# Eight adjoining rows of one batch in each partition, one spreading matmul for a chunk, and negated scores in an attention kernel on eight cores

## The diff under test

A chunk is now 16 batches over 128 partitions, and a partition holds 8 adjoining rows of one batch. A load or a store moves 4 of the 8 rows, so the 128 pieces of 4 KB of one transfer lie 8 KB apart. One value for each partition replaces one for each group: the top, the sum of weights, the slot. Chunks 0 and 1 have one spreading matmul and one bank; chunks 2 and 3 have two banks. Scores are kept negated, so that the exponential takes the top as its bias and the subtraction on VectorE is gone. The two masks are cast and turned apart, the second one behind the first dot products.

```diff
-    rows_of = "(k g b) (j r) d -> k (b j) g r d"
-    clicked_v = clicked.rearrange(rows_of, g=GROUPS, b=BATCHES, r=ROWS)
+    rows_of = "(k b) (j r) d -> k (b j) r d"
+    clicked_v = clicked.rearrange(rows_of, b=BATCHES, r=PAIRS)
...
+WIDE_BANK = ((0, 0), (1, 1), (2, 3), (0, 1))
...
-                for g in range(GROUPS):
-                    half = slice(g * ROWS, (g + 1) * ROWS)
-                    sp.dma_start(clicked_sb[k][:, half, :], clicked_v[k][:, g]).then_inc(clicked_in[k][g], 16)
+                for h in range(HALVES):
+                    rows = half_of(h)
+                    sp.dma_start(clicked_sb[k][:, rows, :], clicked_v[k][:, rows, :]).then_inc(clicked_in[k][h], 16)
...
-                    sp.dma_start(out_v[k][:, g], out_sb[k][:, half, :]).then_inc(stored, 16)
+                    sp.dma_start(out_v[k][:, half_of(h), :], out_sb[k][:, half_of(h), :]).then_inc(stored, 16)
...
-            nc.vector.memset(slot_of[:], 0.0).then_inc(slots_zeroed, 1)
-            for k in range(CHUNKS):
-                nc.vector.memset(row_top[k][:], 0.0).then_inc(tops_zeroed, 1)
...
-            for g in range(GROUPS):
-                nc.vector.tensor_copy(slot_of[:, g, g * BATCHES:(g + 1) * BATCHES], batch_of[:]).then_inc(slot_of_ready, 1)
...
-            for m in range(2):
-                nc.vector.tensor_tensor(masks_q[:, m], ...
+            cast_mask(0)
             dve.wait_ge(v_h_ready, 1)
...
-                        out=product[k][:, i, :], in0=clicked_sb[k][:, i, :], in1=v_h_ps, scale=1.0, scalar=0.0,
+                        out=product[k][:, i, :], in0=clicked_sb[k][:, i, :], in1=v_h_ps, scale=-1.0, scalar=0.0,
...
-                    op0=ALU.add, op1=ALU.min).then_inc(h_masked, 1)
+                    op0=ALU.subtract, op1=ALU.max).then_inc(h_masked, 1)
...
-            def below_top(k):
-                dve.wait_ge(top_kept, k + 1)
-                nc.vector.tensor_tensor(by_group(exponent[k][:]), by_group(s_hm[k][:]),
-                                        over_rows(top_wide[k][:, 0:GROUPS]), ALU.subtract).then_inc(exponents, 1)
...
-                wide = [P, GROUPS, ROWS, SMALL]
-                nc.vector.tensor_tensor(
-                    weights[k][:, :, 0:SMALL].rearrange("p (g r) s -> p g r s", g=GROUPS),
-                    by_group(terms[k][:]).unsqueeze(3).to_broadcast(wide),
-                    slot_of[:].unsqueeze(2).to_broadcast(wide), ALU.mult).then_inc(weights_ready, 1)
+                wide = [P, PAIRS, BATCHES]
+                nc.vector.tensor_tensor(weights[k][:, :, 0:BATCHES], terms[k][:].unsqueeze(2).to_broadcast(wide),
+                                        slot_of[:].unsqueeze(1).to_broadcast(wide), ALU.mult).then_inc(weights_ready, 1)
...
             clicked_dots(0, 0, None)
+            cast_mask(1)
...
-            dve.wait_ge(masks_ready, 2)
+            dve.wait_ge(floor_ready, 1)
...
-                for g in range(GROUPS):
-                    if GROUPS * k + g >= WIDE_BANKS:
-                        rows_taken, rows = taken(k - WIDE_BANKS // GROUPS, g)
+                for h in range(len(set(WIDE_BANK[k]))):
+                    if k == LAST:
+
+                        rows_taken, rows = taken(h, HALVES - 1)
                         pe.wait_ge(rows_taken, rows)
-                    nc.tensor.matmul(wide_of(k, g), spread_to[:, g, :], user[k][:], start=True,
+                    nc.tensor.matmul(wide_of(k, h), spread_to[:], user[k][:], start=True,
                                      stop=True).then_inc(users_ready, 1)
...
-                act.wait_ge(exponents, k + 1)
-                nc.scalar.activation(terms[k][:], exponent[k][:], ACT.Exp).then_inc(terms_found, 1)
+                act.wait_ge(top_kept, k + 1)
+                nc.scalar.activation(terms[k][:], s_hm[k][:], ACT.Exp, scale=-1.0,
+                                     bias=top_wide[k][:, 0:1]).then_inc(terms_found, 1)
```

More of the change, by code:

```diff
@@ L15 @@
 PAIRS = 8
-GROUPS = 2
-ROWS = PAIRS // GROUPS
-BATCHES = 8
+HALVES = 2
+ROWS = PAIRS // HALVES
+BATCHES = 16
 SPAN = P // BATCHES
@@ L50, in candidate_attention_kernel @@
     KT = HID // P
-    CHUNKS = B // (GROUPS * BATCHES)
-    MASK_ROWS = B // 2
+    CHUNKS = B // BATCHES
     SLOTS = CHUNKS * PAIRS
-    SMALL = GROUPS * BATCHES
     STRIP = 32
     STRIPS = P // STRIP
-    WIDE_BANKS = 4
-    assert H == C == SPAN * ROWS and D == 256 and MASK_ROWS == 4 * CHUNKS * GROUPS
+    MASK_ROWS = B // 2
+    MASK_PARTS = MASK_ROWS // CHUNKS
+    assert H == C == SPAN * PAIRS and D == 256 and B == CHUNKS * BATCHES
     assert CHUNKS == len(POOLED_CLICKED) == len(POOLED_CAND)
@@ L66, in count @@
         return sum(len(rows) for rows in pooled[:k])
-    rows_of = "(k g b) (j r) d -> k (b j) g r d"
-    clicked_v = clicked.rearrange(rows_of, g=GROUPS, b=BATCHES, r=ROWS)
-    cand_v = cand.rearrange(rows_of, g=GROUPS, b=BATCHES, r=ROWS)
-    out_v = out.rearrange(rows_of, g=GROUPS, b=BATCHES, r=ROWS)
+    rows_of = "(k b) (j r) d -> k (b j) r d"
+    clicked_v = clicked.rearrange(rows_of, b=BATCHES, r=PAIRS)
+    cand_v = cand.rearrange(rows_of, b=BATCHES, r=PAIRS)
+    out_v = out.rearrange(rows_of, b=BATCHES, r=PAIRS)
     w1_v = w1.rearrange("(p t) n -> p t n", t=KT)
@@ L89, in candidate_attention_kernel @@
         out_sb = per_chunk("out", [P, PAIRS, D])
-        ones = sb("ones", [P, SMALL * SPAN])
+        ones = sb("ones", [P, P])
         ident = sb("ident", [P, P])
-        from_batch = sb("from_batch", [P, BATCHES])
-        batch_of = sb("batch_of", [P, BATCHES])
+        from_slot = sb("from_slot", [P, BATCHES])
         from_own = sb("from_own", [P, P])
         same_batch = sb("same_batch", [P, P])
-        slot_of = sb("slot_of", [P, GROUPS, SMALL])
+        slot_of = sb("slot_of", [P, BATCHES])
         user_of = sb("user_of", [P, STRIP])
-        spread_to = sb("spread_to", [P, GROUPS, P])
-        mask_quarter = sb("mask_quarter", [MASK_ROWS, 4], BF16)
-        mask_group = sb("mask_group", [MASK_ROWS, CHUNKS * GROUPS], BF16)
+        spread_to = sb("spread_to", [P, P])
+        mask_part = sb("mask_part", [MASK_ROWS, MASK_PARTS], BF16)
+        mask_chunk = sb("mask_chunk", [MASK_ROWS, CHUNKS], BF16)
         warm = sb("warm", [1, 1])
@@ L114, in candidate_attention_kernel @@
         masks_u8 = sb("masks_u8", [MASK_ROWS, 2 * P], U8)
-        masks_q = sb("masks_q", [MASK_ROWS, 2, 4, P], BF16)
-        cap = sb("cap", [P, SLOTS])
+        masks_q = sb("masks_q", [MASK_ROWS, 2, MASK_PARTS, P], BF16)
+        floor = sb("floor", [P, SLOTS])
         keep = sb("keep", [P, SLOTS])
@@ L122, in candidate_attention_kernel @@
         s_hm = per_chunk("s_hm", [P, PAIRS])
-        row_top = per_chunk("row_top", [P, BLOCK])
+        row_top = per_chunk("row_top", [P, 1])
         row_top_turned = per_chunk("row_top_turned", [P, BLOCK])
-        top = per_chunk("top", [P, GROUPS])
+        top = per_chunk("top", [P, BLOCK // SPAN])
         s_c = per_chunk("s_c", [P, PAIRS])
         top_wide = per_chunk("top_wide", [P, BLOCK])
-        exponent = per_chunk("exponent", [P, PAIRS])
         terms = per_chunk("terms", [P, PAIRS])
         weights = per_chunk("weights", [P, PAIRS, STRIP])
-        batch_sum = per_chunk("batch_sum", [P, GROUPS])
+        batch_sum = per_chunk("batch_sum", [P, 1])
         user = per_chunk("user", [P, D])
@@ L148, in candidate_attention_kernel, with wide_of, half_of @@
         user_ps = ps("user_ps")
[L149 to L158, removed]
+        wide_ps = [ps(f"wide_ps{n}") for n in range(4)]
+        def wide_of(k, h):
+            return wide_ps[WIDE_BANK[k][h]][:, 0:D]
+        def half_of(h):
+            return slice(h * ROWS, (h + 1) * ROWS)
         bias_ps = wide_ps[2][:, 0:KT + 1]
[L161 to L165, removed]
+        masks_ps = [wide_ps[3][:, m * SLOTS:(m + 1) * SLOTS] for m in range(2)]
+        clicked_in = [[sem(f"clicked_in{k}_{n}") for n in range(HALVES)] for k in range(CHUNKS)]
+        cand_in = [[sem(f"cand_in{k}_{n}") for n in range(HALVES)] for k in range(CHUNKS)]
         w1_in = sem("w1_in")
@@ L173, in candidate_attention_kernel @@
         ident_ready = sem("ident_ready")
-        from_batch_ready = sem("from_batch_ready")
-        batch_of_ready = sem("batch_of_ready")
-        slots_zeroed = sem("slots_zeroed")
+        from_slot_ready = sem("from_slot_ready")
         slot_of_ready = sem("slot_of_ready")
@@ L193, in candidate_attention_kernel @@
         bias_ready = sem("bias_ready")
+        mask_parts_ready = sem("mask_parts_ready")
         masks_cast = sem("masks_cast")
         masks_turned = sem("masks_turned")
-        masks_ready = sem("masks_ready")
+        floor_ready = sem("floor_ready")
+        keep_ready = sem("keep_ready")
         h_multiplied = sem("h_multiplied")
@@ L206, in candidate_attention_kernel @@
         top_found = sem("top_found")
-        exponents = sem("exponents")
         top_kept = sem("top_kept")
@@ L233, in candidate_attention_kernel, with taken, spread @@
```

(143 more changed lines are left out.)

3 lines of the change are left out of this document (removed).

## The program it belongs to

```python
v_c = W1[:, :d].T @ w2
v_h = W1[:, d:].T @ w2
bias = jnp.dot(w2, b1) + b2[0]
scores = einsum('bcd,d->bc', cand, v_c)[:, :, None] + einsum('bhd,d->bh', clicked, v_h)[:, None, :] + bias
scores = where(mask_hist[:, None, :], scores, finfo.min)
weights = where(mask_cand[:, :, None], softmax(scores, axis=-1), 0.0)
user_vector = einsum('bch,bhd->bcd', weights, clicked)     # (512, 64, 256), float32
```

## The kernel as it stood

| | |
|---|---|
| time, median of 3 runs (lowest to highest) | 48.11 us (46.81 to 48.36) |
| profiled execution: its own time | 46.56 us |
| span of its slowest core (of all cores) | 44.8 us (43.5 to 44.8) |
| busy: PE, DVE, ACT, POOL | 27.6, 29.0, 23.5, 20.8 us |
| read, written from DRAM by the core | 8.92 MB, 4.19 MB |
| share of 16 DMA engines taken by the queue of loads and stores | 86.5% |

### Its profile

The page is one execution under the profiler, slowest core; times in us unless marked ns, Lnnn a source line. Parts: engine busy times, 40 slices in busy tenths (PEclk is TensorE's granted clock), DMA queues, the critical chain, the costliest instruction groups (busy, mean ns, idle before and its releaser), DMA issues. The chain is left out here.

```text
span 44.8 us, 793 instructions; the slowest of 8 cores (43.5 to 44.8 us)
## 1 busy us (share of the span) xinstructions
PE 27.6 (62%) x196; PEld 22.6 (50%) x196; DVE 29.0 (65%) x153; ACT 23.5 (52%) x84; POOL 20.8 (46%) x51
## 2 busy tenths in 40 slices
PE   0999002999999999599619939079998540000000
PEld 0997002787999993499119823077993510000000
DVE  2000006999969969999789999599999939200000
ACT  0480000030887437627299779989979988500000
POOL 4830000009999089078977597594396420000000
PEclk9999999999999999999999999965589999965555
DMA  0058998999999989999999999989997979999710
GB/s 0 0 121 261 264 219 290 322 296 344 300 311 336 337 318 278 263 311 362 388 333 384 358 322 315 369 256 384 413 424 326 417 285 391 388 355 351 296 59 4
DMA packets 3798, 13.16 MB, mean 294 GB/s; under 512 B 594, under 2 KB 594, under 8 KB 3794
## 3 DMA queue, kind: packets, MB, share of 16 engines
q1 hardware_dynamic: 3600, 13.11, 86.5%
q10 hardware_dynamic: 194, 0.01, 0.3%
HBM read 8.92 MB, written 4.19 MB: 293 GB/s over the span
## 5 line engine op out<-in xcount | busy, mean ns | idle before, releaser
L299 POOL TENSOR_TENSOR pool_product<-clicked,v_h 128x256 f32<-128x256 f32 x12 | 8.9, 764 | 9.4 <-ACT v_h L651 7.5
L680 ACT ACTIVATE out<-wide_ps,scale 128x256 f32<-128x256 f32 x24 | 9.8, 470 | 0.5 <-DVE scale L470 0.4
L557 PE MATMUL wide_ps<-ones 128*128 128x128 f32 x54 | 8.3, 323 | 1.2 <-POOL ones L278 1.2
L399 DVE CUSTOM_DVE_ANT_0 cand<-cand,v_c_ps 128x256 f32<-128x256 f32 x23 | 8.9, 400 | 0.0
L557 PEld LDWEIGHTS wide_ps<-ones 128*128 128x128 f32 x54 | 7.8, 233 | 1.2 <-POOL ones L278 1.2
L390 DVE CUSTOM_DVE_ANT_0 product<-clicked,v_h_ps 128x256 bf16<-128x256 f32 x20 | 7.7, 407 | 0.5 <-ACT keep L658 0.4
L613 PE MATMUL wide_ps<-user,spread_to 128*128 128x256 f32 x16 | 5.5, 472 | 3.9 <-ACT user L668 3.9
L305 POOL TENSOR_TENSOR cand<-cand,v_c 128x256 f32<-128x256 f32 x9 | 6.4, 734 | 1.4 <-DMA cand<-in_cand_dram 1.4
L613 PEld LDWEIGHTS wide_ps<-user,spread_to 128*128 128x128 f32 x16 | 3.2, 222 | 6.2 <-ACT user L668 5.8
L641 ACT ACTIVATE product<-pool_product 128x256 bf16<-128x256 f32 x12 | 5.0, 417 | 1.7 <-POOL pool_product L299 1.7
L619 PEld LDWEIGHTS user_ps<-ones 128*128 128x128 f32 x36 | 5.4, 224 | 0.3
(11 more groups left out here) (58 smaller groups left out, 37.7 us busy)
## 6 DMA issues: line engine op xcount, KB each, us to landing
clicked<-in_clicked_dram SPq DMA_DIRECT2D x8, 512.0 KB, 12.3
cand<-in_cand_dram SPq DMA_DIRECT2D x8, 512.0 KB, 17.5
out_dram<-out SPq DMA_DIRECT2D x8, 512.0 KB, 5.0
w_sb<-in_w_dram SPq DMA_DIRECT2D x1, 512.0 KB, 6.1
vectors_sb<-in_vectors_dram ACTq DMA_DIRECT2D x1, 2.0 KB, 6.3
masks_u<-in_masks_dram ACTq DMA_DIRECT2D x1, 8.0 KB, 6.6
bias_terms<-in_b_dram ACTq DMA_DIRECT2D x1, 0.0 KB
```

The costliest lines, as they stand in the source:

```text
L299: nc.gpsimd.tensor_tensor(pool_product[k][:, n, :], clicked_sb[k][:, i, :], v_h[:], ALU.mult).then_inc(h_multiplied, 1)
L399: last = nc.vector.tensor_tensor_reduce(out=cand_sb[k][:, i, :], in0=cand_sb[k][:, i, :], in1=v_c_ps, scale=1.0, scalar=0.0, op0=ALU.mult, ...
L557: nc.tensor.matmul(wide_ps[0][:, 0:P], ones[:, 0:P], ones[:, 0:P], start=True, stop=True)
L680: nc.scalar.activation(out_sb[k][:, i, :], wide_of(k, i // ROWS), ACT.Copy, scale=scale[k][:, i:i + 1]).then_inc(users_taken, 1)
```

## A guess before measuring

Taken as bound by transfers: stores issued earlier bring about half a microsecond, perhaps one, so the span falls from 44.8 to about 44.2 us; forecast 47.3 us, between 46.0 and 48.6 us. No sum from span to forecast was given.

## Timing with the edit

New time over old: 1.108, so slower.

The changed kernel took 52.33 us (median of 5 runs, 51.77 to 52.52) beside 47.49 us for the kernel before in the same rounds (46.81 to 48.36): the ratio is 1.108, with a 95% interval from 1.088 to 1.128. It is slower. The profiled execution took 52.36 us; its slowest core, core 4, has a span of 50.6 us, and all eight have 48.5 to 50.6 us.

The account below looks back on a forecast made before the run.

Parts of the forecast that it names:

- What bounds the kernel: Whole kernel: transfers bind it; sixteen DMA engines busy seven to nine tenths from the fourth slice, no load waiting for work.
- The same bytes in the same pieces of 4 KB, so the same rate: Loads and stores: the change moves the same bytes in the same 4 KB pieces; queue time before was 38.8 us.
- The spacing of the pieces: Transfers: pieces 8 KB apart might lower the rate by a twentieth, adding nearly 2 us, to about 50 us.
- The work saved on VectorE: VectorE: 0.3 to 0.4 us less of each chunk's work, and 0.5 to 1 us at the start; little reaches the end directly.
- The subtraction under the top: VectorE, each of four chunks: the change removes this subtraction, 0.167 us each.
- Placing the weights: VectorE: about half of the 0.451 us that this step takes would go.
- One mask cast: VectorE at the start: a cast of 0.672 us moves from ahead of the first dot products to behind them.
- Stores issued earlier: Store queue: stores start about 0.5 us earlier, fill slices at seven tenths near the end, and bring about 0.5 us, perhaps one.
- The backlog at the end: After the last store is issued: 5.2 us of queue, about 1.9 MB, between three and four stores of 0.52 MB.
- Loads alone: Queue rate: some 300 to 340 GB/s without stores, against 384 to 424 GB/s where stores run beside loads.

## Looking back

### Why the prediction was wrong

**The cause.** The change made the kernel slower by 10.8% (ratio 1.108; 52.33 us against 47.49 us) since each of its transfers takes every second block of 4 KB of a tensor: only even or only odd ones, counted from the tensor's start. The eight cores then move fewer bytes in the same time while their DMA engines stay busy. With that address pattern put into the kernel before, and no other line altered, it took 52.34 us (ratio 1.115). With the changed kernel's transfers made contiguous it took 47.48 us (ratio 1.014), and with two blocks taken and two left 46.74 us (ratio 0.996, with an interval that includes no difference).

**What bounds the kernel: right.** It was said that transfers bind it. The time that the queue's packets took grew from 38.8 us (86.5% of 44.8 us) to 45.5 us (89.9% of 50.6 us), by 6.7 us, and the span of the slowest core by 5.8 us. On core 4 the last candidate rows landed at 38.0 us instead of 32.4, and VectorE waited for rows for 6.2 us instead of 1.7.

**The same bytes in the same pieces of 4 KB, so the same rate: wrong, and this is the step that failed.** The forecast took the rate over from the kernel before. Pieces and packets are indeed the same (3600 packets, 13.11 MB), but from 18 to 25 us core 4 got 205 GB/s where it had got 314, at a share of 0.97 and 1.01 of its 16 DMA engines' time. The spacing of the pieces was named as the strongest way to a slower time, and sized as a twentieth of the queue time, nearly 2 us, to about 50 us; it was a sixth (6.7 of 38.8 us). Any slowdown of over 2% was given a chance of 0.22.

**Spacing as such is not the cause.** With loads of single blocks 8 KB apart, and stores of two blocks taken and two left, the kernel took 50.4 us; with the loads' single blocks 12 KB apart and the same stores it took 46.8 us (ratio 0.994): the wider gap, and every piece still alone, but even and odd blocks by turns. Exchanging the two halves on every second partition, with the rest of the changed kernel as it is, gave 46.79 us. Loads and stores both lose: with the loads alone on every second block the kernel took 3.6 us longer than with the loads 12 KB apart (50.4 against 46.8 us), with the stores alone 1.8 us longer than with contiguous transfers (49.29 against 47.48 us). The sum, 5.4 us, is about the whole loss, 4.8 us over the kernel before and 5.6 us over two blocks taken and two left.

The Trainium skill ("DMA: Bandwidth & Descriptors", section "Latency and other measured facts") tells of a kin of this, in copies whose rows are 16 KB long: with rows 512 KB apart in DRAM they move 207 GB/s, with rows 4 MB apart 103, and with 4 KB more than 4 MB 214; that the channels of the memory are hit in step is named there as an inference. These runs agree in one point, at a pitch of 8 KB: 4 KB more between the pieces gave back 3.6 us (50.4 to 46.8 us). They show addresses and rates, not what happens inside the memory.

**The work saved on VectorE: mis-sized.** A gain of 0.3 to 0.4 us a chunk and of 0.5 to 1 us at the start was estimated. The subtraction under the top did go (0.67 us in all). Placing the weights was to halve; it still writes 128 by 128 elements, since 16 batches have taken the place of two groups' 16 slots, and took 471 ns against 451 (with two blocks taken and two left, so at the old rate). One mask cast was to move, at 0.672 us; a mask is now cast into 8 parts instead of 4, and one cast took 1.21 us, nearly as long as the two before together (1.3 us). In that run VectorE was busy 28.9 us, against 29.0 us before: what went was given back.

**Stores issued earlier: did not happen.** At the old rate (two blocks taken, two left) the first store was issued at 23.9 to 25.1 us over the cores, before at 23.8 to 25.7 us. The rest of the rewrite (negated scores, one spreading matmul, the later second mask) gained nothing that could be measured: at the addresses of the kernel before it was slower by 1.4% (ratio 1.014, interval 1.007 to 1.022), and where a transfer mixes even and odd blocks it was level (ratio 0.996 with two blocks taken and two left, 0.999 with the halves exchanged on every second partition). Why contiguous transfers come out over the mixed ones was not looked into.

**Sums and readings of the prediction that do not hold.** The backlog at the end was worked out as about 1.9 MB, from 5.2 us at 355 to 391 GB/s. In those 5.2 us (39.4 to 44.6 us) the queue moved 215 GB/s on average, so about 1.1 MB, some two stores instead of three to four; the last two slices of the page read 59 and 4 GB/s at one tenth and less. Loads alone were read as 300 to 340 GB/s and loads with stores beside them as 384 to 424, but the four slices ahead of the first store (25.1 us) read 333 to 388, and one at 256 stands among those behind it. The forecast of 47.3 us does not follow from the span of 44.2 us that was given for it: the profiled execution before took 1.8 us more than its span, which makes 46.0 us.

**Left open.** Every second block is not slow at all times: from 10 to 18 us the changed kernel's cores got 320 to 330 GB/s, where those of the kernel before got 311 to 325, and what starts and ends the slow stretches was not found. No run took single blocks of one parity at a step that is no power of two (24 KB, say), so "only even or only odd blocks" is not told apart from "single blocks a power of two apart, from 8 KB on". Each run used all eight cores, so whether one core alone would lose as much is not known. A kernel that computes the reference with the new layout and mixed blocks was not tried: the runs with mixed blocks left the masks as they were.

### What to carry to other kernels

When a change of layout leaves the bytes and the size of the pieces alone, still write down which DRAM blocks one transfer takes: going from contiguous transfers to every second 4 KB block cost 11% here in a kernel bound by its transfers. Taking two blocks and leaving two, or letting every second partition move its halves in the other order, gave the rate back without a contiguous transfer. And read the GB/s beside the share that the DMA engines are busy: here they moved 205 GB/s at a share of 0.97, and 314 at 1.01. Both arrangements of the compute engines' work took the same time under the slow addresses (52.34 and 52.33 us), so the place to look was the transfers.

### What the runs showed of the hardware

- Eight cores that load and store every second 4 KB block of their tensors: from 18 to 25 us 205 to 256 GB/s a core at a DMA share of 0.94 to 1.00, where contiguous transfers gave 314 to 358 GB/s and two blocks taken, two left gave 322 to 336 GB/s. From 10 to 18 us every second block gave 320 to 330 GB/s.
- An address pattern that begins with a dimension of 2 ran on about two of the sixteen DMA engines (13.2% of their time): 53 GB/s and 247.96 us, five times the kernel before. The same bytes under patterns that begin with 64 or 128 took 85.3 to 89.9% of the sixteen.
